# Second layer of a graph network on one core: from four scatter-added tables to rows laid out in order of source block

## The chip, the cores and the metric

One of the eight cores of a Trainium2 chip runs the whole program. The metric is the time of one execution on the device in microseconds (us). The engines are TensorE (PE; PEld is its weight load), VectorE (DVE), ScalarE (ACT), GpSimd (POOL) and SyncE (SP). SP issues most of the DMAs; POOL issues the indirect ones, whose rows are picked by an index column in SBUF.

## The reference

There are N = 12500 nodes with 128 features each and E = 400000 edges, sorted by `dst`. A first layer is attention over edges, the second a weighted sum over the same edges read the other way round; each is added to its input and normalised.

```python
x = _layernorm(x + L0(x, node_vec, edge_weight, edge_attr_64, [src, dst], ...))
# L0: q, k, v = x @ Wq + bq, ...; e = [cos((node_vec[src] - edge_weight) * w + b), attr] @ We
#     alpha = q[dst] . (k[src] + e) / sqrt(64) for 2 heads; softmax over the edges of a dst
#     out = segment_sum((v[src] + e) * a, dst) + x @ Wskip + bskip
# L1: rows = src, cols = dst, vals = edge_weight
gathered = vals[:, None] * x[cols]
agg = jax.ops.segment_sum(gathered, rows, num_segments=N_NODES)
x = _layernorm(x + agg @ W.T + b)
```

In the second layer the rows that are read (`dst`) come in order, those that are summed into (`src`) at random.

## The kernel before

The edges are cut into 3125 tiles of 128, the nodes into NB = 98 blocks of 128. Since `dst` is sorted, a tile touches one or a few neighbouring blocks. The kernel is written out for each engine: every engine has its own stream of instructions, and semaphores order them. Long loops are unrolled, 16 steps (UNROLL0) in the first layer and 8 (UNROLL1) in the second; the helper `at(i, k, (stage, ahead), ...)` puts into step k of a body the stage of the step that is `ahead` steps later, so the order of the pairs is the order of the engine's instructions.

**Preparation.** `table_rounds` turns src, dst and weight into `tables` (128 partitions, one column for each tile), which is also stored in `tables_scratch`. A cumulative count of tiles that lie before each block gives the walk: 880 steps (STEPS) of G = 4 tiles with their blocks. `nodes` projects x (q, k, v and skip rows to DRAM).

**First layer**, 880 steps in rounds of 8 (ROUND). SP runs `step_loads` in a loop of its own, one round a turn. A round begins with four stores of zeros, one to each of the tables `part_scratch0` to 3 (L516), which the second layer adds into; then each step (`step_load`) reads the walk's values into registers (L375), loads the index column `took` of the step eight later (L479), the edge attributes (L494, L495), the node row (L498), the block of q (L501) and a row for the softmax (L510); the last step of a round also fetches the next piece of the walk (L489). POOL gathers k, v and the time of the source node, four indirect DMAs a step (L574, `kv<-kv_scratch`), and starts the angles (L584, L588). PE, ACT and DVE do the rest, with the sums of each block in SBUF (`acc`).

**Between the layers** `close0` normalises layer 0 in place in `acc` (14 groups of 7 blocks), while POOL and DVE work out `col1_i` and `place1_i`: which tile and which block each pair takes.

**Second layer**, 3232 pairs of a tile and a block (PAIRS), 4 a step, 808 steps (STEPS1), 101 loops. In a step
- ACT copies the tiles' columns (`take1`, L954);
- DVE makes one-hots of dst within the block, weighted (L1370); PE turns src into rows (L775) and DVE compares all with all (`same_stage`, L1378) and counts earlier equals (`twin_stage`, L1388): an edge whose source occurs earlier in its tile goes to a spare row, because rows of one scatter-add must not repeat;
- PE mixes the two (L785), ACT copies (L961), PE multiplies with the block of h in `acc` (L795), ACT copies the rows to `sum_ring` (L967);
- POOL adds them into DRAM: four indirect DMAs with addition (L623), pair g of a step always into table g, each after the landing of the one before in its table.

**Close.** ACT loads the four tables' blocks (L983), PE adds and transposes them (L817), ACT copies (L996), PE multiplies with W1 (L831), DVE adds and normalises (L1421 to L1444), SP stores.

## Time and profile before

| | us |
|---|---|
| median of three runs | 12991.24 (12975.81 to 13007.55) |
| the profiled execution's own time | 13007.18 |
| its span, first to last instruction | 13005.3 |
| busy: PE, PEld | 8100.4 (62%), 7292.4 (56%) |
| busy: DVE | 7068.6 (54%) |
| busy: ACT | 4266.7 (33%) |
| busy: POOL | 9121.0 (70%) |
| DMA | 1205.63 MB, 93 GB/s on the mean |

The profiled execution lies within the runs. A share of busy time is a mean over stages: POOL's 70% are 63% in the first layer and 84% in the second. SP does not stand among the engines because issuing instructions is not counted as busy; where it is the limit shows in the chain of work that ended last and in its own queue. "issue" is time in which an engine waited for nothing that the profile shows. SPq and POOLq are the queues of SP and POOL. PEclk is the granted clock of PE as a share of 2.4 GHz; 0.5 is its lower level, 1.2 GHz.

### The profile page before, as it was taken

The page shows a single profiled execution, that of the slowest core. Times are in us where ns is not written, and L with a number is a line of the kernel's source. Part 1 is how long each engine was busy: PE and PEld are TensorE (multiplying, and loading weights), DVE is VectorE, ACT ScalarE, POOL GpSimd, SP SyncE. Part 2 cuts the span into 40 slices and gives each one's busy share as a digit, 9 for nine tenths or more (in the row PEclk, how much of TensorE's full clock was granted, in tenths as well). Part 3 has the DMA queues.
Part 4 walks back from the last instruction along what each step waited for, and adds up shares of the span by engine and source line. Part 5 has one row for each costly group of instructions (what it writes and reads, how often), then busy time and mean ns, then how long its engine had stood idle before and what let it go on. Part 6 is the DMA issues. An engine that isn't in the chain of part 4 may idle for free.

```text
span 13005.3 us, 218222 instructions
## 1 busy us (share of the span) xinstructions
PE 8100.4 (62%) x44603; PEld 7292.4 (56%) x44604; DVE 7068.6 (54%) x23935; ACT 4266.7 (33%) x14084; POOL 9121.0 (70%) x7644
## 2 busy tenths in 40 slices
PE   5666666766666666666645555555555555555555
PEld 3666666666666666666545555555555555555555
DVE  4666666666667666767673333333333333333334
ACT  1444444444444444444432222222222222222221
POOL 2666666666666666666638888888888888888884
PEclk8777777777778777778866666666666666666667
DMA  6555555555555555555533333333333333333335
GB/s 178 145 142 140 144 141 144 147 141 141 142 141 145 142 141 145 145 142 144 143 71 35 35 35 35 35 35 35 35 35 35 35 35 35 35 35 35 35 35 119
DMA packets 1702984, 1205.63 MB, mean 93 GB/s; under 512 B 753625, under 2 KB 1475613, under 8 KB 1702653
## 3 DMA queue, kind: packets, MB, share of 16 engines
q0 software_dynamic: 634368, 675.42, 31.3%
q1 hardware_dynamic: 1017470, 503.69, 15.0%
q10 hardware_dynamic: 51072, 25.69, 0.7%
q8 instruction: 27, 0.44, 0.0%
q14 instruction: 47, 0.39, 0.0%
HBM read 924.83 MB, written 279.22 MB: 93 GB/s over the span
## 4 chain that ended last, share of the span: by engine, by line
issue 27%; SPq 23%; DMA 21%; POOL 18%; PE 4%; DVE 3%; another core or an unknown queue 1%; ACT 1%; DVEq 1%; POOLq 0%; ACTq 0%
DMA part_scratch<-kve,idx 20%; POOL part_scratch L623 18%; SPq L479 3%; SPq L498 3%; SPq L495 3%; SPq L510 3%; SPq L501 3%; SPq L494 3%; SPq L375 2%; SPq L516 2%; PE bank L717 1%; PE bank L708 1%; SPq L273 1%; SPq L470 1%
## 5 line engine op out<-in xcount | busy, mean ns | idle before, releaser
L623 POOL DMA_INDIRECT part_scratch<-kve,idx x3232 | 5124.5, 1586 | 1057.8 <-issue 950.9
L574 POOL DMA_INDIRECT kv<-kv_scratch,took x3520 | 3534.8, 1004 | 2539.1 <-issue 1308.6
L775 PE MATMUL bank<-ident,kv 128*128 128x128 f32 x3232 | 747.2, 375 | 2401.1 <-DVE ohT L1378 2312.0
L1404 DVE TENSOR_TENSOR idx<-kv,twins 128x4 int32<-128x4 f32 x808 | 131.7, 163 | 3622.8 <-DMA part_scratch<-kve,idx 3622.8
L775 PEld LDWEIGHTS bank<-ident,kv 128*128 128x128 f32 x3232 | 485.5, 186 | 2579.5 <-ACT kv L954 2224.3
L873 ACT ACTIVATE wv<-tables,weights 128x65 f32<-128x65 f32 x7040 | 1771.6, 337 | 2.9 <-PE bank L717 2.3
L785 PE MATMUL bank<-ohT,oh 128*128 128x128 f32 x6464 | 1643.4, 434 | 148.3 <-DVE oh L1370 137.4
L785 PEld LDWEIGHTS bank<-ohT,oh 128*128 128x128 f32 x6464 | 1407.2, 321 | 421.0 <-DVE oh L1370 354.5
L880 ACT ACTIVATE featT<-bank 96x512 f32<-96x512 f32 x880 | 519.6, 590 | 3163.8 <-remote 1202.5
L961 ACT ACTIVATE oh<-bank 128x512 f32<-128x512 f32 x808 | 482.4, 597 | 3255.8 <-PE bank L785 3255.8
L690 PE MATMUL bank<-ident,feat 128*96 128x128 f32 x3520 | 700.1, 333 | 1326.2 <-DMA feat<-in_edge_attr_dram 995.6
L717 PE MATMUL bank<-wv,oh 128*128 128x130 f32 x7040 | 1301.8, 343 | 179.5 <-DVE acc L1289 90.4
L795 PE MATMUL bank<-acc,oh 128*128 x6464 | 1383.2, 387 | 0.0
L1137 DVE TENSOR_TENSOR tables<-kv,bank 128x512 f32<-128x512 f32 x880 | 599.7, 681 | 1440.9 <-remote 1343.0
L795 PEld LDWEIGHTS bank<-acc,oh 128*128 128x128 f32 x6464 | 1348.1, 307 | 0.0
L717 PEld LDWEIGHTS bank<-wv,oh 128*128 128x128 f32 x7040 | 1190.9, 253 | 228.8 <-issue 213.4
L708 PE MATMUL bank<-qb,ohT 128*128 128x128 f32 x7040 | 1238.3, 331 | 69.5 <-issue 68.6
L698 PE MATMUL bank<-We,featT 96*128 96x128 f32 x7040 | 1103.5, 307 | 233.2 <-ACT featT L880 181.1
L690 PEld LDWEIGHTS bank<-ident,feat 128*96 128x96 f32 x3520 | 448.4, 150 | 1421.2 <-issue 1140.8
L708 PEld LDWEIGHTS bank<-qb,ohT 128*128 128x128 f32 x7040 | 1170.8, 249 | 84.9 <-issue 84.0
L698 PEld LDWEIGHTS bank<-We,featT 96*128 96x128 f32 x7040 | 1015.2, 222 | 282.4 <-ACT featT L880 190.5
L967 ACT ACTIVATE kve<-bank 128x512 f32<-128x512 f32 x808 | 482.4, 597 | 1413.9 <-DMA part_scratch<-kve,idx 1396.8
(166 smaller groups left out, 10369.0 us busy)
## 6 DMA issues: line engine op xcount, KB each, us to landing
kve<-nodes_scratch SPq DMA_DIRECT2D x880, 256.0 KB
feat<-in_edge_attr_dram SPq DMA_DIRECT2D x880, 96.0 KB
kv<-kv_scratch,took POOLq DMA_INDIRECT x3520
qb<-q_scratch SPq DMA_DIRECT2D x880, 64.0 KB
part_scratch<-kve,idx POOLq DMA_INDIRECT x3232
part_scratch<-zrow SPq DMA_DIRECT2D x440, 64.0 KB
feat<-in_edge_attr_dram SPq DMA_DIRECT2D x880, 32.0 KB
kv<-part_scratch ACTq DMA_DIRECT2D x56, 448.0 KB, 5.5
```

What stands on the lines that cost most here:

```text
L574: pool.indirect_dma_start(kv[:, k, g, :], None, kv_d, bass.IndirectOffsetOnAxis(ap=took[:, j, g, 0:1].bitcast(I32), axis=0)).then_inc(s_ga ...
L623: pool.indirect_dma_start(part_d[g], bass.IndirectOffsetOnAxis(ap=idx[:, k, g:g + 1], axis=0), sum_ring[:, k, g, :], None, compute_op=ALU. ...
L690: op = pe.transpose(featT_ps[:, g * P:(g + 1) * P], feat[:, k, g, :], ident[:, :])
L698: op = pe.matmul(e_ps[st.k % 2][:, g * P:(g + 1) * P], featT[:, st.k % 2, g * P:(g + 1) * P], We1[:, :], start=True, stop=True)
L708: op = pe.matmul(q_ps[st.k % 2][:, g * P:(g + 1) * P], ohT[:, r, g * P:(g + 1) * P], qb[:, r, :], start=True, stop=True)
L717: op = pe.matmul(agg_ps[st.k % 2], oh[:, st.k % QS, g, :], wv[:, st.k % 2, g, :, :].rearrange("p h c -> p (h c)"), start=(g == 0), stop=(g ...
L775: op = pe.transpose(banks[0][:, g * P:(g + 1) * P], taken[:, st.k, 0, g:g + 1].to_broadcast([P, P]), ident[:, :])
L785: op = pe.matmul(banks[1][:, g * P:(g + 1) * P], oh[:, r, g, :], same[:, r, g, :], start=True, stop=True)
L795: op = pe.matmul(banks[2 + st.k % 2][:, g * P:(g + 1) * P], mix[:, r, g * P:(g + 1) * P], acc[:, bass.ds(places[g], C)], start=True, stop= ...
L873: op = act.activation(wv[:, st.k % 2, g, h, :], vR[:, st.k, g, h, :], ACT.Copy, scale=weights[:, st.k // ROUND, g, st.k % ROUND, h:h + 1])
L880: act.activation(featT[:, st.k % 2, :], featT_ps, ACT.Copy).then_inc(s_featc, 1)
L1137: dve.tensor_tensor(vR[:, st.k, :, :, 0:CH], kv[:, st.k % KS, :, C:2 * C].rearrange("p g (h c) -> p g h c", h=HEADS), e_ps[st.k % 2][:, :] ...
```

## The change

The four tables go. In their place stands one buffer in DRAM, `message_scratch`, with a row for each edge (129 numbers: the 128 of the weighted row and the source). A row's place is worked out ahead, so that rows come to lie in order of the source's block (98 blocks of 128 sources) and no two share a place. The scatters are plain ones, without addition and without a wait for one another. Because the order would be complete only at the end, the 3125 tiles are cut into six parts (`turns_of`: 672, 576, 512, 448, 448 and 469 tiles). While the pairs of the next part are laid, the rows of the part before are loaded again, 256 at a time (a segment, `seg_loads`), and summed by PE and DVE into an accumulator in SBUF.

- *Preparation.* DVE and PE count how many edges of each part have their source in each block (`h_...`, over 25 chunks of 128 tiles, two one-hots of 16 and 7 columns to a tile), and DVE derives from it where each block starts. This stands behind the projections on DVE; `s_tab` reaches 2 behind it, and SP waits for that ahead of the first loads of layer 0. The source blocks are also stored as bf16 (`block_scratch`). `tables` has a fourth column.
- *First layer.* The four stores of zeros a round are gone. `tables`, `vR`, `qb` and others share one arena with the later accumulator.
- *Pairs*, 808 steps as before: DVE compares a row of source blocks with the partition's number (`in_blk_stage`, bf16), counts along it (`count_stage`, a scan over 98 x 512), keeps the own count (`found_stage`); PE sums over partitions (`rank_stage`: four matmuls with one column), ACT writes the place to the ring (`posw_stage`), then `take1`, `rel_stage`, `row1_stage` in bf16, `onehot1_stage`, `sum1_stage`, `rows_out` (four copies with the weight as scale) and the scatter. Stages run up to 10 steps ahead. The mixing, the equality tests and the twins are gone.
- *Segments*, three a step from loop 26 to loop 115 (2145 in all; loops 101 to 115 have no pairs): SP loads 132 KB, ACT `seg_rel_stage`, DVE `seg_onehot`, PE `agg1_stage` (two fp32 matmuls), DVE `seg_add`. There are 6 tiles for messages (MT), 3 banks (BR). At the head of each loop SP waits until the scatters of the loop before the last have landed.
- *Close.* The accumulator is in SBUF already transposed; PE multiplies it with W1 directly.

The diff, cut to its core:

```diff
+BEGIN = 26; PER = SEGMENT * UNROLL1      # SEGMENT = 3
+RING1, MT, BR = 4, 6, 3
...
             def step_loads(i):
...
-                for part in part_d:
-                    sp.dma_start(part[bass.ds(i * (CLEAR * P), CLEAR * P), :].rearrange("(j p) c -> p j c", p=P),
-                                 zrow[:, :].unsqueeze(1).to_broadcast([P, CLEAR, C])).then_inc(s_zero, 16)
...
+            def row_load(st):
+                wait(sp, s_inblk, st.before(KS))
+                sp.dma_start(blk_row[0:NB, st.k, :], blk_d[bass.ds(st.s * (G * P), G * P)].rearrange("(a n) -> a n", a=1)
+                             .to_broadcast([NB, G * P])).then_inc(s_msg[st.k], 16)
+            def seg_loads(i, k):
+                q = PER * (i - BEGIN) + SEGMENT * k
+                rows = several(mybir.EngineType.SP, seg_row_i[0:1, bass.ds(q, SEGMENT)], TRASH // 2 - P)
+                for b in range(SEGMENT):
+                    sg = Segment(Step1(i, k), b)
+                    wait(sp, s_sagg, sg.before(MT))
+                    sp.dma_start(mt[:, sg.slot(MT), :, :], msg_pairs[bass.ds(within(rows[b], TRASH // 2 - P), P), :, :]).then_inc(s_took[sg.slot(MT)], 16)
...
             def scatters(i):
                 for k in range(UNROLL1):
                     st = Step1(i, k)
                     pool.wait_ge(s_rows, st.s + 1)
                     pool.wait_ge(s_idx1, st.s + 1)
+                    pool.nop(nofuse=True)
                     for g in range(G):
-                        wait(pool, s_scat[g], 16 * st.s)
-                        pool.nop(nofuse=True)
-                        pool.indirect_dma_start(part_d[g], bass.IndirectOffsetOnAxis(ap=idx[:, k, g:g + 1], axis=0),
-                                                sum_ring[:, k, g, :], None, compute_op=ALU.add).then_inc(s_scat[g], 16)
+                        pool.indirect_dma_start(msg_d, bass.IndirectOffsetOnAxis(ap=idx[:, k, g:g + 1], axis=0),
+                                                sum_ring[:, k % RING1, g, :], None).then_inc(s_scat[k % RING1], 16)
...
+                    if pairs:          # PE
+                        at1(i, k, (row1_stage, 3), (rank_stage, 7), (sum1_stage, 1))
+                    if segs:
+                        for b in range(SEGMENT):
+                            seg(i, k, b, 1, pairs, agg1_stage)
...
+                    if pairs:          # ACT
+                        at1(i, k, (posw_stage, 6), (rows_out, 0))
+                    if segs:
+                        for b in range(SEGMENT):
+                            seg(i, k, b, 2, pairs, seg_rel_stage)
+                    if pairs:
+                        at1(i, k, (take1, 5), (off_stage, 3))
...
+                    if segs:           # DVE
+                        for b in range(SEGMENT):
+                            seg(i, k, b, 1, pairs, seg_onehot)
+                    if pairs:
+                        at1(i, k, (onehot1_stage, 2), (carry_stage, 9), (count_stage, 9))
+                    if segs:
+                        seg(i, k, 0, 0, pairs, seg_add)
+                    if pairs:
+                        at1(i, k, (place_stage, 0), (found_stage, 8))
...
+                        at1(i, k, (rel_stage, 4), (in_blk_stage, 10))
...
+                        at1(i, k, (pick_stage, 1))
...
-                for g in range(G):     # close: the four tables are no longer added
-                        op = pe.matmul(banks[2 + n % 2][:, b * P:(b + 1) * P], f_part[k][g][:, j * C:(j + 1) * C], ident[:, :],
-                                       start=(g == 0), stop=(g == G - 1))
```

## Rows read from the trace of the kernel before

**Rows 1.** Busy time by stretch (first layer, second layer, close); columns in first row.

```profile
core 0: us, PE busy (x) PEld busy (x) DVE busy (x) ACT busy (x) POOL busy (x), PEclk, DMA share, GB/s
300.00:6514.00 6214.00, 4143.46 (x26478) 3879.05 (x26477) 4252.44 (x9842) 2749.77 (x8781) 3888.58 (x4316) 0.78 0.55 143
6752.70:12861.30 6108.60, 3585.32 (x16111) 3135.22 (x16109) 2384.37 (x12880) 1370.16 (x4825) 5124.44 (x3232) 0.66 0.38 35
12861.30:13005.30 144.00, 114.47 (x980) 113.02 (x980) 86.37 (x349) 19.11 (x42) 0.00 (x0) 0.91 0.76 224
```

**Rows 2.** Chain that ended last, 7000 to 12500 us; piece: start, us, what.

```profile
by line: DMA part_scratch<-kve,idx 42.9%; POOL part_scratch L623 38.6%; issue 18.3%; POOLq L622 0.2%; POOLq L273 0.0%; POOLq L619 0.0%
...
8404.31 3.53 DMA part_scratch<-kve,idx
```

**Rows 3.** Instructions by line, 7000 to 12500 us; busy us, mean ns | idle before.

```profile
L623 POOL DMA_INDIRECT part_scratch<-kve,idx x2910 | 4614.0, 1586 | 886.4 <-issue 857.4 <-DMA part_scratch<-kve,idx 28.9
```

**Rows 4.** Waits of SP's queue, 1000 to 6500 us: total, times, longest.

```profile
SPq L498 <- DVE ohT L1149: 5.0, 12, 0.8
```

**Rows 5.** Chain that ended last, 1000 to 6500 us, by line.

```profile
by line: issue 35.5%; SPq L479 6.4%; SPq L498 6.1%; SPq L495 5.8%; SPq L501 5.5%; SPq L510 5.5%; SPq L494 5.3%; SPq L375 4.5%; SPq L516 3.5%; another core or an unknown queue 2.9%; PE bank L717 1.5%; PE bank L708 1.4%; SPq L273 1.2%; SPq L4
```

**Rows 6.** Timeline of SP, two stretches of one round: start us, us, instruction.

```profile
3187.10 0.72 SPq L510 DMA_DIRECT2D kve<-nodes_scratch  x1
3195.77 1.31 SPq L516 DMA_DIRECT2D part_scratch<-zrow  x4
3197.97 0.36 SPq L479 DMA_DIRECT2D took<-tables_scratch  x1
...
3207.07 0.35 SPq L479 DMA_DIRECT2D took<-tables_scratch  x1
...
3211.24 0.35 SPq L479 DMA_DIRECT2D took<-tables_scratch  x1
...
3217.59 0.35 SPq L479 DMA_DIRECT2D took<-tables_scratch  x1
...
3225.59 0.70 SPq L479 DMA_DIRECT2D took<-tables_scratch  x1
```

**Rows 7.** Timeline of POOL, the same stretch; in brackets its idle time before.

```profile
3209.89 0.94 POOL L574 DMA_INDIRECT kv<-kv_scratch,took  x1 [7.07 <-DVE kve L1142]
...
3216.83 1.20 POOL L574 DMA_INDIRECT kv<-kv_scratch,took  x1 [0.19 <-issue]
...
3226.25 0.94 POOL L574 DMA_INDIRECT kv<-kv_scratch,took  x1 [0.30 <-issue]
```

**Rows 8.** Line L516 alone: duration ns min/median/max, first and last start.

```profile
L516 SPq DMA_DIRECT2D part_scratch<-zrow x440: 3/318/734, 233.4 to 6523.9; - x147
```

**Rows 9.** Timeline of DVE and SP in the preparation.

```profile
83.72 1.09 DVE L1102 TENSOR_TENSOR kv<-kv,feat 128x896 f32<-128x896 f32 x1
...
222.17 10.68 DVE L1112 MEMSET acc<- 128x12740 f32 x1 [2.58 <-issue]
...
226.71 3.25 SPq L479 DMA_DIRECT2D took<-tables_scratch  x4
```

**Rows 10.** Instructions by line and shape, 1000 to 6500 us.

```profile
L574 POOL DMA_INDIRECT kv<-kv_scratch,took x3053 | 3069.5, 1005 | 2021.3 <-DVE kve L1142 1062.7 <-issue 928.2 <-DMA kv<-kv_scratch,took 27.4
L1178 DVE TENSOR_TENSOR oh<-irow,rel 128x512 f32<-128x512 f32 x763 | 522.0, 684 | 0.0
L1125 DVE TENSOR_TENSOR feat<-feat,brow 128x256 f32<-128x256 f32 x381 | 158.0, 415 | 0.0
L1202 DVE TENSOR_TENSOR_SCAN oh<-oh 16x512 f32<-16x512 f32 x96 | 120.4, 1254 | 0.0
```

**Rows 11.** POOL's DMA queue, 1000 to 6500 us, then 7000 to 12500: packets, MB.

```profile
q0 software_dynamic: 146566, 402.00, 27.5%
q0 software_dynamic: 419040, 190.90, 38.2%
```

**Rows 12.** Timeline of PE: four fp32 matmuls (eight instructions) at either clock.

```profile
3004.30 1.94 PE L717 MATMUL bank<-wv,oh 128*128 128x130 f32 x8
...
3011.10 1.13 PE L717 MATMUL bank<-wv,oh 128*128 128x130 f32 x8
```

More of the change, by code:

```diff
@@ L32, with turns_of @@
 PI = float(np.pi)
+SEGMENT = 3
 PI_BELOW = float(np.nextafter(np.float32(PI), np.float32(0)))
+def turns_of(begin, per, loops, tiles, blocks):
+    found, first, step = [], 0, 0
+    while first < tiles:
+        i = begin + step // per
+        end = tiles if i >= loops else min(32 * (i - 5), tiles)
+        assert end > first
+        steps = -(-(end - first) // 2) + blocks - 1
+        found.append((first, end - first, step, steps))
+        first, step = end, step + steps
+    return found
 def build(nc, x, src, dst, attr, weight, node_vec, time_w, time_b, Wq, bq, Wk, bk, Wv, bv, We, Wskip, bskip, W1, b1, out):
@@ L1112, in _ @@
+            dve.tensor_scalar(node_of[:, :], base_was, icol[:, 0:1], FAR, ALU.add, ALU.mult).then_inc(s_tab, 1)
+            dve.wait_ge(s_tab, 2)
             dve.memset(acc[:, :], 0.0)
```

649 lines of the change are left out of this document (465 added, 184 removed).

## The prediction

> **What bounds the kernel now.** I read the stretches first, then for each stage the chain that ended last, then the queue of SyncE (SP), then the durations. [rows 1] cut the span: the first layer from 300 to 6514 us, the scatters of the second layer for 6108.6 us, and a close of 144.0 us. What lies around them is preparation (to 300) and the change of layers (6514 to 6753).
>
> The second layer hangs on GpSimd (POOL): in [rows 2] the chain is only landings of the scatter-add, POOL L623 and issue. 3232 scatter-adds at 1.586 us and 0.30 us idle ahead of each ([rows 3]: 886.4 us over 2910) make 1.89 us each, 4 to a step: 7.55 us, and 6108.6 / 808 = 7.56 us.
>
> The first layer is bound by SP's own instructions. [rows 4]: in 5500 us SP's queue waited for others hardly at all, the worst line 5.0 us in total; and in the chain there [rows 5] "issue" and the SPq lines have over 75% together. A round of 8 steps takes 6214 / 108 = 57.5 us. [rows 6] show how uneven SP is: one step from L479 to L479 takes 4.17 us (3207.07 to 3211.24), another 8.00 us (3217.59 to 3225.59). [rows 7] say what differs: POOL is idle from 3202.8 to 3209.9 in the fast one, and lays gather after gather from 3216.8 to 3227.2 in the slow one. And at the head of a round there is a hole of 8.7 us (3187.10 to 3195.77), half of it beside gathers. So SP runs at about half speed beside long runs of POOL's indirect DMAs. That is the fact which decides what the new second layer costs, because now SP works there too.
>
> **The change, part by part** (against the profiled 13005.3 us of span, 13007.2 us of its own time, 0.12% above the median 12991.2).
>
> 1. First layer, four clears a round taken away (L516). [rows 8]: 440 DMAs, median 0.318 us, plus their moves and one or two address instructions. Least gain: the four at SP's fast price and 5 small instructions, 4 x 0.36 + 5 x 0.07 = 1.8 us a round, 200 us (what follows the head of the round could be as slow in their place). Most: the piece from 3193 to 3197.97, 4.8 us a round, 530 us. Below nothing: no, nothing is added in the loop. POOL (32 gathers at 1.30 and four pairs of small operations at 1.0, 45.6 us a round) and VectorE (68% busy in [rows 1]) stay below the round, so SP's saving is kept. I take 3.2 us a round, between the ends: **-350 us**.
>
> 2. Preparation, the histogram. It stands on VectorE's queue behind the projections, and SP's first load of the layer now waits for it (s_tab 2); 226.71 in [rows 9] moves with it. 24.4 chunks of 128 columns make one-hots of 2048 and 896 elements. The 896-element operation took 1.09 us, so 2048 take 2.2 to 2.5: 24.4 x 3.3 = 80 us. Ahead of it 7 passes over 3128 columns (at the same 1.1 ns a column 3.4 us at most, half for some: 15 to 20 us); behind it some 30 small operations at 0.15 to 0.8 us, two trips to TensorE, 15 us. Three early passes for the block rows, 6 to 10 us, fall mostly into VectorE's wait for TensorE's L647; one more copy a round of tables on ScalarE hides under VectorE's. **+110 us** (90 to 140). The clearing of acc at 10.68 us ran beside the first gathers and will do so again.
>
> 3. Change of layers. POOL's clearing of the arena (12672 columns, VectorE needs 10.68 for as much) lies beside VectorE's closing of layer 0, the index arithmetic stays. The new pipeline is 10 steps deep where the old one was 4, filled at VectorE's 3.3 us a step: **+35 us** (15 to 60).
>
> 4. Pairs alone, loops 0 to 25, 208 steps. What is the price of a plain scatter? No row has one. From above it is the scatter-add, 1.56 to 1.586 us; from below the gather, 1.005 us on the mean [rows 10], and I leave out anything lower since both place 128 rows by an index column. [rows 11] say which it is nearer to: the 3053 gathers put 146566 packets on POOL's queue, 48 each, the 2910 scatter-adds 419040, 144 each. With 16 small ones in both, that is four rows to a packet against a packet for each row. Adding seems to be what needs a packet and its work for each row. I take 1.00 + 0.30 us, so 5.2 us a step. VectorE there: scan 1.25, two of 512 at 0.68, in_blk (512 too, but bf16: at most 0.68, I take 0.5), four small ones 0.7, 3.8 us in all; ScalarE about 3; SP one load. POOL sets it: 208 x 5.2 = 1082 us.
>
> 5. Pairs and segments, 600 steps, the largest term. By engine and step:
> - POOL 5.2.
> - VectorE 3.8, and 3 segments: 3 x 0.415 for the one-hots (L1125, the same 256 elements) and 3 x 0.28 for the adds (0.684 at 512 and 0.415 at 256 elements give 0.28 at 128) make 5.9; in a row each costs about 0.08 less, so 5.2 to 5.9, its register load aside.
> - TensorE: a group of four fp32 matmuls takes 1.94 us at the lower of its clocks (1.2 GHz) and 1.13 at 2.4 GHz [rows 12]. A step has one such group (sum1), one and a half for the segments, up to one for the ranks' weights and about a third for the rows: 3.8 groups, 4.3 to 7.4 us. At the granted 0.78 of [rows 1] 5.3.
> - SP: by the diff some 20 instructions a step (the block rows' load, a register load, three message loads with wait and address) and 15 to 20 at each loop's head, where the first layer has 22 and 20. Scaled, a step is 3.8 us with POOL idle and 7.3 beside it, and the head of a loop 1 us a step. With POOL busy 5.2 us: in 5.2 - 0.8 us SP does 0.60 of a step, the other 0.40 takes 1.5 us, with the head 6.9; with a lighter head 6.3.
> - Then the ring of six message tiles: a load waits for the sum of two steps earlier, and ScalarE, in order, waits for it before the pick-up (take1) that later stages need. A landing takes 3.5 us or so (the scatter-add's in [rows 2]), with SP's share 5; with that, the rank, sum1, one and a half groups and small ones, some 12 us for two steps.
>
> So POOL hands the lead to SP, with this loop next to it: 6.6 us a step, 3960 us. SP waits at each loop's head for four scatter semaphores of a loop ago; these have landed by then, and queued behind are only its own loads.
>
> 6. Segments alone, 15 loops, 120 steps, no POOL: SP 3 loads, 3 us; TensorE 1.6 to 2.9; VectorE 2.5; the ring loop 2.9. I take 3.4: 408 us.
>
> 4 to 6 make 5450 us for 6108.6: **-658 us**. This layer no longer has the mixing matmuls, twins or equality tests, which were covered by POOL and free.
>
> 7. Close. No part tables to load, transpose and add; what is left is VectorE, 86.4 us busy of 144.0 [rows 1], with gaps 14 x 7.3 and ends 10: **-32 us**.
>
> Sum: 13007 - 350 + 110 + 35 - 658 - 32 = **12110 us**, 0.931 of the profiled run.
>
> **A rule against the change.** L574's mean of 1.005 us in [rows 10] is over the 0.94 of the single one in [rows 7], so something holds POOL up a little. The Trainium skill, "SBUF — State Buffer", section "SBUF: two separate sides", says that VectorE in a two-port mode locks GpSimd out and starves descriptor generation; the new bf16 comparison would be such an operation, once a step, and if it blocked for its whole time the POOL-bound stage would have 208 x 0.3 = 60 us more. The same skill, "DMA: Bandwidth & Descriptors", section "SWDGE vs HWDGE vs iDMA", calls DMAs issued from SP immune to this interference. By that, SP would keep its fast price beside POOL; that is rival B, and [rows 6] laid beside [rows 7] speak against it.
>
> **Rivals.**
> - B, SP is not slowed: the 8.00 us step had another cause and SP needs 3.8 + 1. Then POOL and VectorE set the middle at 5.4 us a step: 12110 - 600 x 1.2 = 11390 us. For: a pattern of a few stretches proves little, and a ring of short POOL runs, 4 scatters at a time, may leave SP fast (its slow steps begin late in a run). Against: the two groups just named.
> - C, the ring loop or TensorE's clock sets the middle: with the lower clock most of the time (second layer 0.66, [rows 1]) TensorE alone has 7.4 us, or the loop of six tiles 14 us for two steps. At 7.8 us a step: 12110 + 720 = 12830 us.
> - D, slower: a plain scatter costs what an adding one does, 1.56 us, since it is the direction and not the addition that POOL pays for. Then 208 x 7.5 = 1560 us alone; in the middle POOL runs nearly without a break, SP's slow share grows, 8.2 us a step, 4920; with 408 it is 6890 and the whole 13550 us. It turns slower from about 1.35 us a scatter on.
> - E, the clears gave nothing back (the round is held by the gathers' loop, not by SP): 12460 us. It lies inside the forecast's range.
>
> **How the numbers follow.** Forecast 48% (own range 11750 to 12500, E in it), B 20%, C 18%, D 12%, something that leaves it as it is 2%. The bounds of part 1 are +150 and -180, of 2 and 3 -40 and +55, of part 5 -0.6 and +0.6 us a step. The range of 8 in 10 goes from 11250, which takes in B, to 12950, which takes in C; D is left out. A run of this kernel can tell about 0.2% from no change. Faster 0.87 (forecast, B, C), within 0.2% 0.01, slower 0.12 (D and the rest).
>
> **What would show it.** The round of the first layer (from L489 to L489) at 54 us rather than 57.5 (E: 57). POOL's DMA_INDIRECT at 0.95 to 1.0 us (D: 1.56) and 48 packets a scatter or fewer, not 144. A step of 5.2 us in loops 0 to 25, 6.6 in the middle, with waits on message loads and SPq in the chain (B: 5.4, POOL in the chain; C: ScalarE's seg_rel waiting for landings while SP waits for s_sagg, or TensorE without gaps). SP's first load of the tables (226.71 in [rows 9]) at 337 us. It is wrong if SP waits much in the middle, or if the plain scatter has a price of neither end.

## The result, and the profile after

The change made the kernel slower: 13234.07 us (median of 8, 13218.03 to 13244.47) against 13006.1 us for the kernel before in the same runs, a ratio of 1.0177 (95% interval 1.0165 to 1.0188). The profiled execution took 13236.87 us, its span 13235.0.

Busy time by stretch, with the columns of [rows 1] (first layer; change of layers; pairs alone; middle; segments alone; close):

```profile
core 0: us, PE busy (x) PEld busy (x) DVE busy (x) ACT busy (x) POOL busy (x), PEclk, DMA share, GB/s
407.00:6490.00 6083.00, 4201.30 (x26486) 3909.66 (x26486) 4254.68 (x9843) 2750.46 (x8784) 3893.97 (x4316) 0.79 0.55 142
6490.00:6741.00 251.00, 106.35 (x593) 91.78 (x593) 224.29 (x614) 83.73 (x295) 63.30 (x32) 0.66 0.24 61
6741.00:8059.00 1318.00, 822.45 (x4050) 786.00 (x4051) 633.53 (x1450) 396.16 (x2223) 849.99 (x807) 0.50 0.20 57
8059.00:12750.00 4691.00, 3261.19 (x19225) 3044.98 (x19223) 2826.41 (x7872) 1912.54 (x8425) 2492.97 (x2426) 0.71 0.36 99
12750.00:13130.00 380.00, 211.91 (x1420) 190.35 (x1420) 222.37 (x709) 106.30 (x359) 0.00 (x0) 0.95 0.46 126
13130.00:13235.00 105.00, 49.63 (x216) 45.55 (x216) 89.47 (x361) 4.69 (x16) 0.00 (x0) 0.59 0.19 62
```

No engine is busy over 70% in the middle, and POOL, which bounded the second layer before at 84%, only 53%. The scatter itself has the forecast price, 0.96 us at the median (its line: duration min/median/max in ns, first and last start):

```profile
L831 POOL DMA_INDIRECT message_scratch<-ohT,idx x3232: 953/962/1958, 6741.3 to 12748.7; - x191
```

What answers to [rows 2] and [rows 3], where POOL waited for nothing but landings and "issue", are these waits (total us, times, longest us). First pairs alone, 6760 to 8050 us, then the middle, 8100 to 12700 us:

```profile
PEld bank L1003 <- issue: 480.8, 88, 12.1
ACT kv L1184 <- remote: 438.8, 66, 10.7
PE bank L1003 <- ACT kv L1184: 355.8, 64, 11.8
DVE oh L1724 <- remote: 301.4, 68, 12.6
...
POOL message_scratch L831 <- DVE idx L1738: 1361.1, 264, 6.9
ACT kv L1211 <- DMA kve<-message_scratch: 1255.7, 1305, 5.7
DVE feat L1750 <- remote: 862.2, 262, 6.0
ACT kv L1193 <- issue: 853.9, 1009, 4.1
```

"remote" is a wait whose release the trace puts down to no instruction of this core at that time. In pairs alone it is the largest entry of ScalarE (6.6 us at a time on the mean) and of VectorE (4.4 us). The chain that ended last in pairs alone, 6760 to 8050 us, has the same waits under another name:

```profile
by line: another core or an unknown queue 41.2%; issue 14.9%; PE bank L1003 14.5%; PE bank L1021 13.8%; ACT ohT L1200 2.5%; ACT kv L1193 2.5%; ACTq L507 2.4%; PE bank L1011 1.9%; ACTq L1193 1.7%; ACT kv L1184 1.1%; ACT kv L1206 1.1%; ACTq L
```

POOL does not stand in it. In [rows 2] there is nothing of the kind. The timeline of one such hold-up in pairs alone (start, duration, instruction, idle time before it):

```profile
7507.81 0.18 ACT L1184 ACTIVATE kv<-bank 128x4 f32 x1 [0.44 <-issue]
7508.38 1.57 POOL L831 DMA_INDIRECT message_scratch<-ohT,idx  x1 [0.30 <-issue]
...
7509.79 1.81 PE L1003 MATMUL bank<-ones,featT 98*128 98x1 f32 x8
7510.26 0.96 POOL L831 DMA_INDIRECT message_scratch<-ohT,idx  x1 [0.30 <-issue]
...
7512.45 0.30 ACT L1206 ACTIVATE kv<-kv,mid 128x4 f32<-128x4 bf16 x1
...
7513.31 0.63 PE L1011 MATMUL bank<-ident_b,kv 128*128 128x128 bf16 x4
...
7519.59 0.96 POOL L831 DMA_INDIRECT message_scratch<-ohT,idx  x1 [0.30 <-issue]
7519.75 0.69 DVE L1713 TENSOR_TENSOR featT<-y_all,kv 98x512 f32<-98x512 f32 x1 [3.71 <-remote]
7519.95 0.18 ACT L1184 ACTIVATE kv<-bank 128x4 f32 x1 [7.20 <-remote]
7520.18 1.87 PE L1003 MATMUL bank<-ones,featT 98*128 98x1 f32 x8 [6.23 <-issue]
```

ScalarE's L1184 needs the four rank matmuls (L1003), which end at 7511.60, and ScalarE is free at 7512.75. It starts at 7519.95, and VectorE's L1713, which waits for an earlier count of the same semaphore, at 7519.75. In between POOL lays scatters one behind the other. The trace also records the semaphores' increments; those of VectorE and ScalarE come 0.01 us after the instruction that makes them, TensorE's here up to 13.7 us after the last matmul of the group.

A second thing is in the middle only. ScalarE's pick-up (L1193) is four small copies, 0.50 us together when nothing disturbs them. Here they are 1.2 to 1.5 us apart, and between each and the next the trace has a register instruction of 0.70 to 0.71 us:

```profile
10008.09 0.20 ACT L1193 ACTIVATE kv<-kv 128x4 f32 x1 [0.47 <-issue]
10009.27 0.20 ACT L1193 ACTIVATE kv<-kv 128x4 f32 x1 [0.97 <-issue]
10010.71 0.20 ACT L1193 ACTIVATE kv<-kv 128x4 f32 x1 [1.24 <-issue]
10012.19 0.20 ACT L1193 ACTIVATE kv<-kv 128x4 f32 x1 [1.28 <-issue]
```

### The profile page after: what moved, and what is told of

It is laid out like the page before. It is cut to its first block, busy times and chain, and to the rows that moved or that the text cites. A ratio compares the mean times of both kernels' runs of the same rounds, so it can differ in the third digit from the quotient of the medians.

```text
span 13235.0 us, 272430 instructions
## 1 busy us (share of the span) xinstructions
PE 8847.5 (67%) x52864; PEld 8173.1 (62%) x52865; DVE 8502.2 (64%) x21207; ACT 5308.9 (40%) x20286; POOL 7352.0 (56%) x7644
## 4 chain that ended last, share of the span: by engine, by line
issue 28%; SPq 21%; PE 15%; another core or an unknown queue 10%; DVE 10%; ACT 4%; ACTq 4%; DMA 3%; DVEq 3%; POOL 1%; POOLq 0%
PE bank L1021 3%; PE bank L1003 3%; PE bank L1032 3%; SPq L628 3%; SPq L507 2%; SPq L647 2%; SPq L644 2%; SPq L650 2%; DMA kve<-message_scratch 2%; SPq L643 2%; SPq L659 2%; SPq L706 1%; DVE y_all L1706 1%; ACTq L1193 1%
## 5 line engine op out<-in xcount | busy, mean ns | idle before, releaser
L782 POOL DMA_INDIRECT kv<-kv_scratch,arena x3520 | 3548.0, 1008 | 2510.0 <-issue 1421.7
L831 POOL DMA_INDIRECT message_scratch<-ohT,idx x3232 | 3343.0, 1034 | 2759.2 <-DVE idx L1738 1499.2
L1003 PEld LDWEIGHTS bank<-ones,featT 98*128 98x128 f32 x6464 | 1228.4, 283 | 1588.4 <-issue 1319.0
L1003 PE MATMUL bank<-ones,featT 98*128 98x1 f32 x6464 | 1256.2, 316 | 1383.8 <-ACT kv L1184 1054.6
L1032 PE MATMUL bank<-feat,kve 128*128 128x128 f32 x8640 | 1583.7, 345 | 386.4 <-DVE arena L1758 314.8
L1101 ACT ACTIVATE arena<-arena,weights 128x65 f32<-128x65 f32 x7040 | 1771.5, 337 | 2.7 <-PE bank L940 2.3
L1032 PEld LDWEIGHTS bank<-feat,kve 128*128 128x128 f32 x8640 | 1461.2, 252 | 484.9 <-issue 238.5
L940 PE MATMUL bank<-arena,oh 128*128 128x130 f32 x7040 | 1301.4, 343 | 184.6 <-issue 111.6
L1211 ACT ACTIVATE kv<-kve 128x2 f32<-128x2 f32 x2160 | 638.3, 297 | 1807.0 <-DMA kve<-message_scratch 1544.7
L940 PEld LDWEIGHTS bank<-arena,oh 128*128 128x128 f32 x7040 | 1187.5, 253 | 243.6 <-issue 220.7
L931 PE MATMUL bank<-arena,ohT 128*128 128x128 f32 x7040 | 1246.8, 330 | 136.0 <-issue 134.8
```

Source lines behind the costliest of these rows:

```text
L782: pool.indirect_dma_start(kv[:, k, g, :], None, kv_d, bass.IndirectOffsetOnAxis(ap=took[:, j, g, 0:1].bitcast(I32), axis=0)).then_inc(s_ga ...
L831: pool.indirect_dma_start(msg_d, bass.IndirectOffsetOnAxis(ap=idx[:, k, g:g + 1], axis=0), sum_ring[:, k % RING1, g, :], None).then_inc(s_ ...
L931: op = pe.matmul(q_ps[st.k % 2][:, g * P:(g + 1) * P], ohT[:, r, g * P:(g + 1) * P], qb[:, r, :], start=True, stop=True)
L940: op = pe.matmul(agg_ps[st.k % 2], oh[:, st.k % QS, g, :], wv[:, st.k % 2, g, :, :].rearrange("p h c -> p (h c)"), start=(g == 0), stop=(g ...
L1003: op = pe.matmul(banks[0][:, g:g + 1], found1[0:NB, st.k % 2, g * P:(g + 1) * P], ones[0:NB, 0:1], start=True, stop=True)
L1032: op = pe.matmul(banks[SEG_BANKS[sg.slot(BR)]][:, 0:P], mt[:, sg.slot(MT), a, 0:C], seg_oh[:, sg.slot(RING1), a, :], start=(a == 0), stop= ...
```

## Two measures, and the chips

From the records of each trace I take two numbers for a stage. *Late*: the mean time from the end of the last matmul of a group to the record of its increment, over all of TensorE's increments that have a record. *Slow*: how many register-arithmetic and semaphore instructions (ALU_OP, FUSED_REGOPS, EVENT_SEMAPHORE) of SP, ScalarE and VectorE took 0.6 to 0.8 us, for each 1000 us; their usual time is 0.02 to 0.1 us. A step of the second layer is counted between ScalarE's copies of the rows (L1201; the cut at 8059 us in the table above is a little earlier, so 6.33 and 7.82 us a step there are 6.54 and 7.75 here). A round is from one load of the walk to the next.

The runs fall into two groups: in A the kernel before took 12813 to 12837 us, in B 12981 to 13008, and the first layer of one and the same code 55.1 or 56.3 us a round. What makes the groups isn't shown; the record's chip number 11 stands in both. Each ratio is against the kernel before in the same series; stages are compared within a group where that is possible. e3, e4 and e6 leave work out and were executed once each, so they have no ratio.

| run | group | ratio | first layer: round, late, slow | pairs alone: step, late, slow | middle: step, late, slow |
|---|---|---|---|---|---|
| before | B | 1 | 57.5, 1.88, 175 | 7.56 throughout, 0.01, 0 | |
| after | B | 1.0177 | 56.3, 2.03, 192 | 6.54, 3.69, 31 | 7.75, 3.30, 460 |
| e1_clears_ahead | A | 0.996 | 55.1, 2.15, 197 | | |
| e2_pairs_written_out | A | 1.0143 | 55.2 | 6.21, 2.80, 2 | 7.71, 3.36, 410 |
| e3_no_segments | A | | 55.0 | 6.45, 3.36, 24 | 6.43, 3.15, 21 |
| e4_no_scatters | A | | 55.1, 2.21, 189 | 3.95, 0.01, 0 | 5.55, 0.01, 0 |
| e5_four_in_flight | A | 1.0515 | 55.0 | 7.62, 0.02, 14 | 8.09, 0.04, 40 |
| e8_eight_in_flight | A | 1.0206 | 55.1 | 6.46, 3.39, 20 | 7.79, 3.38, 383 |
| e6_before_plain | A | | 55.6, 1.87, 166 | 6.44 throughout, 3.94, 1 | |
| e7_gathers_eight_in_flight | A | 1.0014 | 56.0, 1.88, 167 | 7.57 throughout | |
| e9_pause_512 | B | 0.974 | 56.2 | 6.62, 0.02, 12 | 6.74, 0.68, 225 |
| e10_pause_1024 | B | 0.9976 | 56.3 | 7.18, 0.07, 3 | 7.06, 0.37, 137 |
| e11_pause_each_dma | B | 1.1116 | 56.3 | 8.77, 0.01, 0 | 8.98, 0.01, 0 |
| e16_pause_one_column | B | 0.9866 | 56.3 | 6.25, 1.61, 40 | 7.18, 2.42, 181 |
| e12_before_gather_pause | B | 0.9712 | 54.0, 0.60, 76 | 7.55 throughout | |
| e13_both_512 | B | 0.9527 | 54.1, 0.58, 84 | 6.65, 0.02, 13 | 6.74, 0.68, 237 |
| e15_512_and_128 | B | 0.9591 | 54.2, 0.56, 78 | 6.38, 0.68, 20 | 7.02, 2.17, 208 |
| e14_both_256 | B | 0.9316 | 52.5, 1.03, 115 | 6.50, 0.04, 14 | 6.66, 1.69, 190 |
| e17_128_1_256 | A | 0.926 | 50.6, 1.38, 132 | 6.27, 0.67, 25 | 6.58, 0.99, 191 |
| e18_before_256 | A | 0.9706 | 52.5, 0.71, 84 | 7.55 throughout | |

## Experiments: what holds the stages

**The four stores alone (e1).** The kernel before; the clears leave the first layer for four large stores at the start.

```diff
-                for part in part_d:
-                    sp.dma_start(part[bass.ds(i * (CLEAR * P), CLEAR * P), :] ...).then_inc(s_zero, 16)
+            for part in part_d:          # ScalarE's queue, ahead of the tables
+                act.dma_start(part.rearrange("(j p) c -> p j c", p=P), zrow[:, :].unsqueeze(1).to_broadcast([P, CLEAR * (STEPS // ROUND), C])).then_inc(s_zero, 16)
```

> The kernel before, with one edit: the 440 stores of zeros (four a round of the first layer, L516) become four large ones, issued once on ScalarE's queue at the start of the preparation. Theory of the forecast (SP's instructions hold the round, so each one saved is saved): a round of 56.3 - 57.5 us falls to 54.3 us, some -350 us in all. Rival (the time of a round is set by something else, SP only fills the rest; the round of the changed kernel, 56.3 us for 57.5, is all there is to get): -130 us. The four large stores may cost 0 to 60 us in the preparation, to be read apart at SP's first load of the walk.

Measured 0.996 (0.9946 to 0.9974), 53 us less. SP's first load of the walk comes at 353 us; in e6, where preparation and first layer are those of the kernel before, at 295. So the stores cost 58 us there and the layer won about 110 (its round is 55.1 us where e6 has 55.6, which alone would be 59). That is near the rival's 130, not the 350: most of SP's saving doesn't reach the round.

**Heads of loops (e2).** Loops 1 to 24 written out on all engines (`for i in range(1, BEGIN - 1)` in place of the loop).

> The changed kernel, with one edit: loops 1 to 24 of the second layer (pairs alone) are written out on all five engines, no branch and no register arithmetic in them. Theory H (stalls behind the branch at the head of a loop, in the trace ScalarE waits 8 to 9 us and VectorE 3.5 us there for nothing that had not long been done): the stage falls from 6.33 us a step to 5.0 to 5.4, 190 to 270 us less in all. Rival (a ring of waits between TensorE at its lower clock, ScalarE and VectorE holds the step): it stays at 6.2 to 6.4, within 30 us.

The stage takes 6.21 us a step. In the same group the stage as it was has 6.45 (e3) and 6.46 (e8), so 0.25 us a step or 50 us are gained: the step is the rival's, the gain a little over its 30 us. With no branch left and hardly a register instruction, TensorE's increments are still 2.80 us late. The branch is not the main cause.

**No segments (e3), no scatters (e4).**

```diff
-                    for g in range(G):
-                        pool.indirect_dma_start(msg_d, ..., sum_ring[:, k % RING1, g, :], None).then_inc(s_scat[k % RING1], 16)
+                    pool.nop(nofuse=True).then_inc(s_scat[k % RING1], 16 * G)
```

> The changed kernel without the segments: no loads of message rows, no seg_rel, seg_onehot, agg1 and seg_add, and no loops 101 to 115; the second layer's sum is left at zero. So 808 steps of pairs alone. If the segments' work is what takes the middle from 6.33 to 7.82 us a step: 808 x 6.33 = 5115 us for the layer. If it is only that the stage is late in the run: above 7. For the slow register instructions (0.7 us each on ScalarE, VectorE and SP, 16 to 20 a loop in the middle and hardly any in pairs alone): theory P (POOL's scatters slow the others' instruction streams) expects them once POOL's scatters are close together, theory L (the loads' traffic or the longer loop bodies) expects none.

> The changed kernel without the scatters: POOL answers each step at once with the same semaphore increments and lays nothing; the segments' loads read as many bytes from six fixed places of another buffer. What is summed is not the message rows. Theory P (POOL's indirect DMAs slow the instruction streams of the others): no instruction of 0.7 us on ScalarE, VectorE and SP in the middle, and the step there falls from 7.82 to 5.5 to 6.3 us. Theory L (the loads' traffic or the long loop bodies do it): they stay, and the step is above 7 us. TensorE alone, at a granted clock of 0.7, needs some 5.6 us a step.

e3 has 6.43 us a step to the end: being late in the run is nothing, the segments cost 1.3 us a step. e4 decides. Its windows (pairs alone, middle), then its largest waits in pairs alone:

```profile
6595.00:7416.00 821.00, 820.54 (x4156) 807.23 (x4156) 645.54 (x1483) 413.01 (x2293) 0.00 (x0) 0.50 0.10 28
7416.00:10742.00 3326.00, 2745.70 (x19116) 2550.25 (x19115) 2768.52 (x7836) 1872.21 (x8363) 0.00 (x0) 0.86 0.33 91
```

```profile
ACT ohT L1199 <- PE bank L1020: 307.8, 190, 1.7
DVE oh L1723 <- PE bank L1010: 149.4, 189, 1.0
```

TensorE works all the time at the lower clock (0.50) and gives 3.95 us a step; no wait is "remote", none over 1.7 us; late 0.01, slow 0. With the scatters the same code needs 6.54 and 7.75, though POOL itself is busy 4.2 us of a step in pairs alone. Against e3 and e2 in the same group (6.45 and 7.71) the scatters cost 2.5 and 2.2 us a step, and not by POOL being full. Of rival C, the loop of the six tiles is out with the same run: the loads and their sums are all in it (from fixed places), and the middle takes 5.55. TensorE's clock isn't, since the middle of e4 was granted 0.86 and the changed kernel 0.71; e17 below settles that, with 6.58 us a step at 0.75.

**The kind of DMA (e6).** The kernel before without `compute_op=ALU.add`.

> The kernel before, with the addition taken from its scatters (compute_op left out), so that a row of a table holds the last edge's message and no sum. Each scatter still waits for the landing of the one before in its table, 4 under way. Price of a plain scatter: 1.00 us by the gathers and by the changed kernel, so POOL's 7.55 us a step fall to 5.2 plus what of the landing is no longer covered, 5.3 to 6.5 us. Theory K (plain indirect DMAs hold up TensorE): waits on TensorE with no releaser in the trace appear, where the second layer of the kernel before has none. Theory F (their number): none.

None of the new pipeline is in this kernel, and it shows the same. The window of its second layer, then its waits from 7000 to 11500 us:

```profile
6539.10:11742.80 5203.70, 2714.95 (x16113) 2550.78 (x16111) 2278.93 (x12882) 1289.47 (x4825) 3128.95 (x3232) 0.74 0.10 41
```

```profile
DVE ohT L1378 <- remote: 2077.5, 361, 14.0
ACT oh L961 <- remote: 1441.3, 249, 16.4
```

6.44 us a step, POOL busy 60%, increments 3.94 us late, where with addition they were 0.01. Beside adding scatters, one every 1.89 us, none of this appears; the addition itself and the slower spacing come together there.

**How many are under way (e5, e8, e7).** POOL waits for the landing of the step before, or before the last.

```diff
+                    ago = Step1(i, k - 1 + UNROLL1 * 1)      # e8: k - 2
+                    wait(pool, s_scat[ago.k % RING1], 16 * G * ((UNROLL1 // RING1) * (ago.i - 1) + ago.k // RING1 + 1))
```

> The changed kernel, with one added wait: ahead of a step's four scatters POOL waits until the four of the step before have landed, so that at most 4 are under way instead of up to 16. The run without scatters showed what they cost the rest: 3.95 us a step for 6.54 in pairs alone, 5.55 for 7.75 in the middle. Theory F (it is the number of plain indirect DMAs under way at once that holds up TensorE's semaphore increments and slows the register instructions of ScalarE, VectorE and SP): increments are on time again and a step is POOL's 5.2 us plus one landing of 2 to 3 us, 7 to 8 us, in both stages alike, without instructions of 0.7 us. Theory K (the kind of DMA alone matters, however few are under way): the stalls stay, and the landing is added to them: 8 us a step alone, 9 to 10 in the middle.

> The same with the scatters of the step before the last: at most 8 under way. Theory F: pairs alone 5.2 to 5.8 us a step, middle 6 to 6.8, some 500 us less than the changed kernel. Theory K: as the changed kernel, 6.3 to 6.6 and 7.7 to 7.9, or slower.

> The kernel before, with one added wait in the first layer: ahead of a step's four gathers POOL waits until the four of the step before the last have landed, so at most 8 are under way instead of up to 32. Theory F: SP's instructions of 0.7 us (863 of them in 6214 us, 10% of its time) and TensorE's late increments go; the round falls from 57.5 us to 50 to 54, 400 to 800 us in all. Theory K: the slow instructions stay, the round is 57 to 60 us.

Four: nothing late, but each step waits for a landing, 7.62 us. That is the number of theory F, but the two other runs speak against F. e8 and e7 changed nothing, and they are weak tests: POOL's added wait ended last only 18 times in all of e8, for 5.5 us together, so eight were hardly ever under way in the first place. e6 decides: by its program it never had more than four under way, and its increments are 3.94 us late. What e5 has and e6 has not is a pause: runs of four scatters (5.2 to 5.4 us) with 2.2 us between.

In the middle of the changed kernel, sorted by the time since POOL began a run, TensorE's increments that fall due while POOL rests are 0.3 us late, those in the first 3 us of a run 1.7, those from 3 to 6 us 5.7. And they come when the run ends: of 1955 increments that fell due in a run and were over 0.5 us late, 1541 are recorded 1 to 2 us after POOL's last scatter of that run. In pairs alone, where a run is 15 us long on the mean, it is 113 of 312.

The mean rate of the scatters doesn't order the runs. In the middle the changed kernel lays one every 1.94 us on the mean and is 3.3 us late; e5 has 2.02 us and 0.04, e9 (below) 1.69 us and 0.68. One thing that differs is the length of an unbroken run: 8.5 us on the mean in the changed kernel, 5.4 in e5, 5.0 in e9.

**A pause (e9, e10, e16, e11).** POOL fills an unused tile and waits for it behind every step's four scatters (e11: every scatter).

```diff
+                    pool.memset(idle[:, :], 0.0).then_inc(s_idle1, 1)     # 512 columns; e10 1024, e16 1, e11 256
+                    pool.wait_ge(s_idle1, st.s + 1)
```

> The changed kernel, with a pause on POOL behind each step's four scatters: it fills an unused tile of 512 columns (by the 10.7 us for the arena's 12672 columns some 0.45 us, with its wait 0.6) before it goes on. Theory R (from about 3 us after POOL has begun to lay plain indirect DMAs without a pause, TensorE's increments come late, 94 to 99 of 100, by 3 to 6 us on the mean, and the instructions of 0.7 us appear; a run of four followed by 2.2 us of waiting shows neither): if 0.6 us is pause enough, the pairs alone take 5.8 us a step for 6.54 and the middle 6.0 to 6.4 for 7.75, 900 us less in all; if it isn't, 6.6 and 7.8 stay. Rival Q (the DMA engines need the time, each landing must be in before the next four): stays at 6.5 and 7.8 or is slower.

> The same with 1024 columns, a pause of 1.0 to 1.2 us. Theory R: if 1.1 us is enough where 0.6 isn't, 6.2 us a step in pairs alone and 6.3 to 6.6 in the middle. Rival Q: 6.5 to 7 and 7.8.

> The changed kernel with a fill of 256 columns behind each single scatter, so that one follows the other after 1.6 to 1.9 us in place of 1.26, as the adding scatters of the kernel before did after 1.89 us, without longer pauses. Theory S (it is the rate: one plain indirect DMA of 128 rows every 1.26 us is more than what carries the increments keeps up with, and the adding ones were slow enough): no late increments, 6.4 to 7.6 us a step by POOL in both stages. Theory R in its strict form (an unbroken run is what hurts, at any rate): late increments stay.

> The changed kernel, second layer alone with a fill of one column behind each step's four scatters: the same instructions as with 512 columns, hardly any time in the fill itself. Theory R (it is the pause between runs of plain indirect DMAs, some 1.5 us in all with 512 columns, that lets the increments through): late increments are back, 6.5 us alone and 7.3 to 7.8 in the middle. Rival (any compute instruction of POOL with a wait on it between the runs is enough, it drains something): 6.2 alone and 6.3 to 6.6 in the middle.

An instruction that does nothing useful takes some 570 us off (from 1.0177 to 0.974 of 12981 us): e9 stands at 0.974 (0.9724 to 0.9757), faster than the kernel before. Theory R had hoped for 900, with 5.8 and at most 6.4 us a step. POOL's timeline as it then runs, and the windows of pairs alone and middle:

```profile
7501.75 1.23 POOL L833 DMA_INDIRECT message_scratch<-ohT,idx  x1 [0.30 <-issue]
7502.97 0.54 POOL L835 MEMSET idle<- 128x512 f32 x1
7504.40 0.96 POOL L833 DMA_INDIRECT message_scratch<-ohT,idx  x1 [0.88 <-issue]
```

```profile
6717.00:8094.00 1377.00, 875.16 (x4193) 813.84 (x4194) 657.34 (x1497) 394.89 (x2297) 984.36 (x1027) 0.50 0.21 57
8094.00:12133.00 4039.00, 3106.39 (x19086) 2925.76 (x19085) 2799.98 (x7827) 1635.51 (x8360) 2900.70 (x2996) 0.76 0.42 114
```

Between two steps POOL now rests 0.54 + 0.88 us from scatter to scatter, where it had 0.30. In pairs alone the pause gives back what it costs (6.62 for 6.54). There the chain that ended last is now POOL's scatters 63.5%, issue 27.2% and the fill 8.1%: with the increments in time POOL sets that stage, as the forecast had it, but with the pause in it. The middle falls from 7.75 to 6.74. Length counts: with 1, 128 (e15), 256 (e14), 512 and 1024 columns the middle's increments are late by 2.42, 2.17, 1.69, 0.68 and 0.37 us, its step is 7.18, 7.02, 6.66, 6.74 and 7.06. POOL's rest behind four scatters is then 1.00, 1.10, 1.21, 1.42 and 1.85 us at the median: lateness goes as the rest comes into the 1 to 2 us after which late increments were recorded above. Below 256 columns lateness costs more, above the pause does. Neither theory of e16 has it whole: with one column, hardly any length, 0.57 of the 1.1 us are gained already, the rest comes with length. What the wait with its bubble does by itself isn't shown. e11, one scatter each 2.2 us, has nothing late and nothing slow at all, as the adding scatters at 1.89 us; it cost 8.98 us a step, more than expected, since from the end of a scatter over the fill and its wait to the next it took 1.18 us and not 0.6.

**The first layer (e12, e18), and both (e13, e14, e15, e17).** The same two lines behind the four gathers of a step; e17 has 128 columns there, 1 in pairs alone and 256 in the middle.

> The kernel before, with a fill of 512 columns behind each step's four gathers in the first layer (POOL has some 12 us of a 57.5 us round free, eight pauses take 5). Theory R: SP's slow instructions (825 between 400 and 6300 us) fall to less than a third and the round to 52 to 56 us, 150 to 600 us in all. Rival (the slow instructions of the first layer have another cause, or the pause is too short): 57 to 60 us a round, up to 200 us more.

> The changed kernel with a pause of 512 columns behind each step's four gathers in the first layer and behind each step's four scatters in the second. If the two effects are separate: the first layer's round falls from 56.2 to about 53 us, pairs alone 6.6 and middle 6.75 us a step, 12250 to 12350 us where the kernel before takes 12980. If the first layer's gain in the kernel before came from room that the changed one doesn't have (its rounds already lack the four stores): 12600.

> The same with 256 columns in both places (0.33 us each, 0.54 for 512). If length above a small amount only costs: pairs alone 6.4, middle 6.5, first layer as with 512 or 0.5 us a round less, 12100 to 12250. If a pause of this length lets the late increments come back: middle 7 or more, above 12400.

> The same with 512 columns in the first layer and 128 in the second (some 0.2 us). First layer as in the one with both 512; in the second, if the time of the pause counts, late increments return and the middle takes 7 to 7.7 us; if the wait with its bubble alone is enough, 6.3 to 6.5 in both stages.

> The changed kernel with the pause of each stage by itself: 128 columns behind each step's four gathers in the first layer, 1 in pairs alone, 256 in the middle. If the first layer goes on gaining as its pause gets shorter (56.3 us a round with none, 54.1 with 512, 52.5 with 256): 51.5 to 52.5 us; if the late increments return as in the second layer with 128: 53 to 55. The second layer: 6.25 and 6.66 us a step. In all 11950 to 12100 in the first case, 12150 to 12350 in the second, where the kernel before takes some 13000.

> The kernel before with 256 columns behind each step's four gathers in the first layer, nothing else. It tells how much of the gain of the changed kernel with pauses is the change's: first layer's round 52.5 to 53.5 us for 57.5, the second layer at 7.55 us a step as ever, 12400 to 12500 us in all. If it comes to 12150 or less, the change is worth nothing even with pauses.

e12 leaves everything of the kernel before as it is and takes 2.9% off; the round of 54.0 us is inside what theory R expected. The chain that ended last, by line, in the first layer of the changed kernel (it is like [rows 5]), and then that of e12:

```profile
by line: issue 32.8%; SPq L628 6.3%; another core or an unknown queue 5.5%; SPq L647 5.4%; SPq L644 4.9%; SPq L650 4.8%; SPq L643 4.6%; SPq L659 4.4%; SPq L507 3.8%; PE bank L940 2.3%; PE bank L931 1.9%; DVE y_all L1477 1.6%; SPq L356 1.6%;
```

```profile
by line: POOL kv L576 45.9%; issue 27.6%; POOL idle L578 6.3%; POOL feat L592 2.9%; DMA kv<-kv_scratch,took 2.2%; PE bank L721 1.7%; PE bank L702 1.6%; PE bank L712 1.4%; PE bank L694 1.4%; another core or an unknown queue 1.4%; ACT wv L877
```

SP has left the chain and POOL with its pause is the bound; slow instructions fall from 175 to 76 for 1000 us (expected: to less than a third), and TensorE's increments from 1.88 to 0.60 us late. Both fall together, so which of the two held the round isn't shown. In e13 each layer keeps the figures of its own pause (54.1 us a round; 6.65 and 6.74 us a step). With the pause the changed kernel's round equals that of the kernel before, 54.1 and 54.0 us: where POOL sets the round, the four stores cost nothing.

e17 is the fastest: 11861 us, 0.926 (0.9242 to 0.9278). The kernel before with its pause (e18) stands at 0.9706 (0.9687 to 0.9724) in the same series, so e17 is 4.6% below it. Not all of that is the change's: e17 pauses 128 columns in the first layer and e18 256, and its round of 50.6 us for 52.5 makes 205 us or 1.6%. That leaves about 3% for the change. With 512 columns in both kernels it is 1.9% (e13's 0.9527 over e12's 0.9712). The forecast had 6.9%. The kernel before with 128 columns wasn't run. e17's stages (first layer, pairs alone, middle):

```profile
376.00:5839.00 5463.00, 4019.14 (x26483) 3776.46 (x26484) 4306.55 (x9856) 2771.51 (x8781) 4041.17 (x5191) 0.82 0.60 158
6091.00:7395.00 1304.00, 868.90 (x4187) 810.70 (x4186) 648.98 (x1486) 398.11 (x2297) 913.43 (x1027) 0.50 0.20 60
7395.00:11338.00 3943.00, 3109.33 (x19092) 2921.94 (x19092) 2791.92 (x7838) 1710.56 (x8360) 2803.92 (x2996) 0.75 0.43 117
```

## Why the prediction failed

Its parts, forecast and measured against the profiled run before (107 + 12 - 131 + 280 - 39 = +229 us, 13235):

| part | forecast | measured | |
|---|---|---|---|
| 1 first layer | -350 | 6083 for 6214: -131 | wrong |
| 2 preparation | +110 | first walk load in the loop at 407, before 299: +107 | right |
| 3 change of layers | +35 | 251 for 238.7: +12 | just under its bounds (15 to 60) |
| 4 pairs alone | 1082 | 1318 | wrong |
| 5 middle | 3960 | 4691 | wrong, largest |
| 6 segments alone | 408 | 380 | right |
| 7 close | -32 | 105 for 144: -39 | right |

*Part 1.* The observation was right: SP runs at half speed beside long runs of POOL's indirect DMAs. The step that failed was "SP's saving is kept". It took SP for a clock that runs by its own instruction count. e1 gives 59 to 110 us for the stores in place of 350, and e12 takes 3.5 us off the round with not one SP instruction fewer, only with POOL's gathers broken up (slow instructions 76 for 175). Case E, no gain at all, was nearer than the forecast, but its mechanism, the gathers' own loop, isn't in the chain either: POOL leads there only once it has the pause.

*Part 4.* The prices in it held: a scatter is 0.96 us at the median and 1.05 on the mean, with 0.30 between; POOL's queue has 102744 packets for the 3212 scatters from 6760 to 12740 us, 32 each; POOL's work makes 5.4 us a step for the 5.2 forecast, VectorE's 3.1 for 3.8. The step that failed is "POOL sets it": the stage took 6.33 us a step for 5.2, and 41.2% of the chain are waits that the trace puts down to nothing of this core, as late increments leave them. I had costed what SP loses beside POOL, and nothing for the others, although 7 us waits of ScalarE for TensorE follow from the same runs. Without the scatters the stage takes 3.95 us (e4). Rival D had the sign, but its mechanism, a plain scatter at 1.56 us, is not there.

*Part 5.* 7.82 us a step is the number of rival C, and its sign was there too (ScalarE's L1211 waiting 1255.7 us for landings, SP for the sums), but not its cause: with the same ring and TensorE at 0.75, e17 takes 6.58, the 6.6 of the forecast. The forecast's own engine, SP, was not the bound either. It waits 766.4 us for "remote" at L706, and of the 2088 slow instructions from 8100 to 12700 us SP has 613, VectorE 540 and ScalarE 935. The forecast had slow instructions for SP alone and took VectorE's and ScalarE's at nothing. So the step that failed is "POOL hands the lead to SP": what TensorE, ScalarE and VectorE lose beside the scatters was a term it did not have, and the scatters cost 2.2 us a step there (7.71 for 5.55 without them).

*What the page of before already showed.* Both largest "remote" waits of the first layer stand in it, and I read past them because they were off the chain:

```profile
L880 ACT ACTIVATE featT<-bank 96x512 f32<-96x512 f32 x880 | 519.6, 590 | 3163.8 <-remote 1202.5
L1137 DVE TENSOR_TENSOR tables<-kv,bank 128x512 f32<-128x512 f32 x880 | 599.7, 681 | 1440.9 <-remote 1343.0
```

Both wait for TensorE, on a kernel of one core. That [rows 2] had none while POOL ran without a break would have told that the adding scatter and the gather differ in more than price.

*The rule against the change.* By the lock that the Trainium skill describes in "SBUF — State Buffer", section "SBUF: two separate sides", pairs alone would have been an estimated 60 us longer. The mean of a scatter there is 1.05 us and its median 0.96, which is of that size; that the lock makes the difference isn't shown, and POOL was not the bound, so it moved nothing. The Trainium skill, "DMA: Bandwidth & Descriptors", section "SWDGE vs HWDGE vs iDMA", calls SP's DMAs immune to the lock it describes; that may hold for the lock, and yet rival B, which I hung on it, is off by 2.4 us a step: SP's instructions are slowed by POOL's DMAs in another way, and vanish from the chain with a pause on POOL (e12).

*Of the signs listed:* the round was 56.3 us (E said 57), the scatter 0.96 us and 32 packets as said, SP's first load 334 us (337 said), and 766.4 us of SP's time in the middle went into waiting, which I had named as what would make it wrong. The scatter's price, also named there, was that of the gather.

## What to carry to other kernels

A wait put down to "remote" or an unknown queue in a kernel of one core is a finding, not noise: lay POOL's timeline beside it. Before an adding or slow DMA on POOL is replaced with a faster one, ask what ran undisturbed beside it; the freed POOL time is not free if its DMAs come in unbroken runs. A pause of half a microsecond behind every four is a test of two lines, and gave the kernel before 2.9%, where the change alone cost 1.8%.

## What the hardware showed

- Plain indirect DMAs of 128 rows, laid by POOL every 1.26 us, hold back TensorE's semaphore increments, from about 3 us into a run, by 3 to 6 us on the mean and up to 21 us; increments of VectorE and ScalarE are never late. It holds for gathers and scatters. Adding scatters every 1.89 us and plain ones every 2.2 us do nothing of it.
- In the same runs register instructions of SP, ScalarE and VectorE take 0.7 us for 0.02 to 0.1, but in number only where SP loads much besides (460 for 1000 us in the middle, 21 in e3 without the segments' loads, 0 in e4 with loads and no scatters).
- In these stretches the trace also lacks many records of increments that happened (10163 records for 15475 increments between 8100 and 12700 us; with adding scatters 7122 for 7141).
- Most of the late increments are let go when POOL stops: in the middle 1541 of 1955 are recorded 1 to 2 us after the last scatter of the run in which they fell due.
- What carries all this isn't shown by any run. The branch isn't it (e2: 2.80 us late without it). A limit of four under way doesn't prevent it (e6: 3.94 us late); e8 and e7 say little on the number, since their limit of eight was hardly ever reached. The mean rate isn't it (1.94 us a scatter and 3.3 us late in the changed kernel, 1.69 us and 0.68 in e9). What goes with lateness is how long POOL lays plain indirect DMAs 1.26 us apart without a rest, and how long it then rests (behind the same four scatters 1.00 us of rest leaves 2.42 us of lateness, 1.85 us leaves 0.37). At 2.2 us apart there is none (e11: 0.01 us). A plain DMA every 1.9 us without any compute instruction between wasn't tried, nor whether pauses of other kinds, useful work of POOL for one, do as well.
